# Rotary projection made once, halves of four heads in 64 rows each, the rotation read from the other half's rows

## The edit

The weights of four heads are put in another order of columns: first the first halves (16 columns) of the four heads, 64 columns, then the second halves. One product then leaves the first halves in rows 0 to 63 and the second halves in rows 64 to 127. The rotated product is no longer made on TensorE: VectorE multiplies the second halves by the sine rows into the first halves' rows and the other way round, in two instructions of 64 rows; the sine table holds the signs. The banks B5 and B6 alternate between halves. The DMAs that bring the parts back are split in two, 16 rows per head each. The order of VectorE's work is as before.

```diff
...
-STACK_DMAS = 10
+STACK_DMAS = 16
...
+        RAWKR = SC[:, 0:KC * 512].rearrange("p (k n) -> p k n", k=KC)
+        RAWQR = SC[:, KC * 512:KC * 512 + 512]
...
                     for j, part in enumerate((0, 0, 1) if side == 0 else (0, 1, 0)):
-                        sp.dma_start(dst[32 * j:32 * j + 32, :, :], rope_parts_d[side, part, :, :]
-                                     .rearrange("(s p) t -> p s t", p=32)).then_inc(stacked, 16)
+                        for e in range(2):
+                            sp.dma_start(dst[32 * j + 16 * e:32 * j + 16 * e + 16, :, :],
+                                         rope_parts_d[side, part, 64 * e:64 * e + 64, :]
+                                         .rearrange("(s p) t -> p s t", p=16)).then_inc(stacked, 16)
...
-                    pool.wait_ge(rope_parts, 2 * n + 2)
+                    pool.wait_ge(rope_parts, 3 * n + 3)
...
                     if rope:
-                        if u >= 2:
-                            pe.wait_ge(rope_parts, u)
+                        o = (B5, B6)[u // 2 % 2]
+                        if u >= 4:
+                            pe.wait_ge(rope_parts, 3 * (u // 2 - 1))
                         if side == 0:
-                            mm(B5, WQR[:, g, :], QC[:, cols], start=True, stop=True)
-                            yield t0 + (1.3 + 1.4 * u) * kf
-                            last = mm(B6, WQX[:, g, :], QC[:, cols], start=True, stop=True)
+                            last = mm(o, WQR[:, g, :], QC[:, cols], start=True, stop=True)
                         else:
-                            for w, o in ((WKR, B5), (WKX, B6)):
-                                if o is B6:
-                                    yield t0 + (1.4 + 1.4 * u) * kf
-                                for k in range(KC):
-                                    last = mm(o, w[:, k, g, :], XTB[:, k, cols], start=(k == 0), stop=(k == KC - 1))
+                            for k in range(KC):
+                                last = mm(o, WKR[:, k, g, :], XTB[:, k, cols],
+                                          start=(k == 0), stop=(k == KC - 1))
...
-                for w, o in ((WKR[:, :, :, :].rearrange("p k w n -> p (k w n)"),
-                              WKX[:, :, :, :].rearrange("p k w n -> p (k w n)")),
-                             (WQR[:, :, :].rearrange("p w n -> p (w n)"), WQX[:, :, :].rearrange("p w n -> p (w n)"))):
-                    w, o = (a.rearrange("p (h e d) -> p h e d", e=2, d=DR // 2) for a in (w, o))
-                    chain[0].go(ve.tensor_scalar(o[:, :, 0, :], w[:, :, 1, :], -1.0, None, ALU.mult))
-                    chain[0].go(ve.tensor_copy(o[:, :, 1, :], w[:, :, 0, :]))
+                for k in range(KC + 1):
+                    src, dst = (RAWQR, WQR[:, :, :]) if k == KC else (RAWKR[:, k, :], WKR[:, k, :, :])
+                    for e in range(2):
+                        chain[0].go(ve.tensor_copy(
+                            dst[:, :, 64 * e:64 * e + 64].rearrange("p w (s d) -> p w s d", s=G),
+                            src.rearrange("p (w s e d) -> p w s e d", w=4, s=G, e=2)[:, :, :, e, :]))
...
-                        ve.tensor_tensor(a, B5, COS[:, cols], ALU.mult).then_inc(rope_parts, 1)
+                        o = (B5, B6)[c]
+                        ve.tensor_tensor(a, o, COS[:, cols], ALU.mult).then_inc(rope_parts, 1)
                         yield t0 + (2.8 * n + 2.2) * k
-                        ve.tensor_tensor(b2, B6, SIN[:, cols], ALU.mult).then_inc(rope_parts, 1)
+                        for first, second in ((slice(0, 64), slice(64, 128)), (slice(64, 128), slice(0, 64))):
+                            ve.tensor_tensor(b2[first, :], o[second, :], SIN[second, cols],
+                                             ALU.mult).then_inc(rope_parts, 1)
...
-            "sinT": np.ascontiguousarray(np.tile(np.sin(ang).T, (4, 1)), np.float32),
+            "sinT": np.ascontiguousarray(np.concatenate([sin, -sin]), np.float32),
...
```

More of the change, by code:

```diff
@@ L182, in build @@
         WKR = sb("WKR", [P, KC, 4, P])
-        WKX = sb("WKX", [P, KC, 4, P])
         WQR = sb("WQR", [P, 4, P])
-        WQX = sb("WQX", [P, 4, P])
         WOB = sb("WOB", [P, KC, C])
@@ L567, in _ @@
             load(WQD[:, :], wqd)
-            load(WKR[:, :, :, :].rearrange("p k w n -> p k (w n)"), wkr.rearrange(kpn, p=P))
-            load(WQR[:, :, :].rearrange("p w n -> p (w n)"), wqr)
+            load(RAWKR, wkr.rearrange(kpn, p=P))
+            load(RAWQR, wqr)
             load(COS[:, :], cosT)
@@ L1055, in run @@
                     elif name == "project":
-                        pe.wait_ge(rope_parts, 8)
+                        pe.wait_ge(rope_parts, 12)
                         pe.wait_ge(lo_ready, 4)
@@ L1514, in tables @@
     ang = np.outer(np.arange(T, dtype=np.float32), inv)
-    ang = np.concatenate([ang, ang], -1)
+    cos, sin = (np.tile(f(ang).T, (4, 1)) for f in (np.cos, np.sin))
     rows = np.arange(32)
-    return {"cosT": np.ascontiguousarray(np.tile(np.cos(ang).T, (4, 1)), np.float32),
-            "sinT": np.ascontiguousarray(np.tile(np.sin(ang).T, (4, 1)), np.float32),
+    return {"cosT": np.ascontiguousarray(np.concatenate([cos, cos]), np.float32),
+            "sinT": np.ascontiguousarray(np.concatenate([sin, -sin]), np.float32),
             "delta8": (rows[:, None] % 8 == np.arange(8)[None, :]).astype(np.float32),
```

## What the kernel has to compute

```python
def _apply_rope(x, cos, sin):                 # x: (batch, head, token, 32)
    d2 = x.shape[-1] // 2
    x1, x2 = (x[..., :d2], x[..., d2:])
    rot = jnp.concatenate([-x2, x1], axis=-1)
    return x * cos[None, None, :, :] + rot * sin[None, None, :, :]

kv_c = rms_norm(x @ W_kv) * g_kv              # 64 wide
q_c = x @ W_q                                 # 128 wide
k_content, v, q_content = heads(kv_c @ W_kdec, 16), heads(kv_c @ W_vdec, 16), heads(q_c @ W_qdec, 16)
k_rope = _apply_rope(heads(x @ W_krope, 32), cos, sin)
q_rope = _apply_rope(heads(q_c @ W_qrope, 32), cos, sin)
q = jnp.concatenate([q_content, q_rope], axis=-1)
k = jnp.concatenate([k_content, k_rope], axis=-1)
out = softmax(causal(q @ k.T * 48 ** -0.5)) @ v
```

## Where the time went without the edit

| | us |
|---|---|
| median of 3 runs (lowest, highest) | 4666.96 (4666.56, 4667.02) |
| span of the profiled execution | 4658.7 |
| TensorE busy (matmuls) | 3565.0 (77%) |
| VectorE busy | 2906.1 (62%) |
| ScalarE busy | 1547.8 (33%) |
| GpSimd busy | 1382.0 (30%) |

### One profiled run, no edit

How to read it: one execution, slowest core, us unless ns; L and a number is a source line. 1 busy time by engine, 2 the same in 40 slices (tenths; PEclk the granted TensorE clock), 3 DMA queues, 4 the chain that set the end, 5 groups by cost and what they waited for, 6 DMA issues and landing times.

```text
span 4658.7 us, 57579 instructions
## 1 busy us (share of the span) xinstructions
PE 3565.0 (77%) x20618; PEld 1884.0 (40%) x20618; DVE 2906.1 (62%) x7506; ACT 1547.8 (33%) x3130; POOL 1382.0 (30%) x1580
## 2 busy tenths in 40 slices
PE   3668877788777887788776887778877788778876
PEld 2333434344434444344343443434444344434323
DVE  5635584865838566585656757486583865749437
ACT  1213333333323333233332333333333333323341
POOL 1321132332414223241323413233141422324214
PEclk8779988899888998899988998889998899989887
DMA  1012101121020210202102111112101121020200
GB/s 57 1 34 74 29 19 35 32 62 34 3 58 10 62 35 3 67 1 62 35 3 67 40 31 28 35 32 62 35 3 35 32 62 34 3 66 1 71 19 10
DMA packets 96911, 160.62 MB, mean 34 GB/s; under 512 B 13905, under 2 KB 33233, under 8 KB 95569
## 3 DMA queue, kind: packets, MB, share of 16 engines
q1 hardware_dynamic: 96592, 156.60, 13.0%
HBM read 81.05 MB, written 58.72 MB: 30 GB/s over the span
## 4 chain that ended last, share of the span: by engine, by line
PE 33%; DVE 27%; issue 17%; POOL 12%; ACT 5%; DMA 4%; SPq 1%; POOLq 0%; DVEq 0%; another core or an unknown queue 0%; ACTq 0%
DVE NM L1327 5%; POOL HQ L683 5%; PE PS L1032 5%; POOL SC L678 3%; PE PS L926 3%; DMA BIG<-content_parts_d 3%; PE PS L807 2%; PE PS L741 2%; PE PS L776 2%; DVE SC L1273 2%; DVE ST L1239 2%; PE PS L777 2%; PE PS L1037 2%; PE PS L759 2%; PE PS L1011 2%
## 5 line engine op out<-in xcount | busy, mean ns | idle before, releaser
L1086 ACT ACTIVATE BIG<-PS 128x512 f32<-128x512 f32 (+3 forms) x1536 | 701.2, 489 | 928.2 <-PE PS L777 925.3
L1327 DVE TENSOR_REDUCE NM<-PS 128x1 f32<-128x512 f32 (+3 forms) x1536 | 803.8, 549 | 126.1 <-PE PS L762 108.0
L759 PE MATMUL PS<-BIG 128*128 128x512 f16 (+3 forms) x1536 | 498.0, 355 | 302.9 <-DVE NM L1327 210.9
L776 PE MATMUL PS<-BIG 128*128 128x512 f16 (+3 forms) x1536 | 514.7, 342 | 132.0 <-ACT BIG L1086 50.3
L926 PE MATMUL PS<-WGU_hi,SC 128*128 128x352 f16 x2048 | 500.2, 339 | 79.8 <-DVE SC L1447 67.4
L678 POOL TENSOR_TENSOR SC<-SC 128x352 f16<-128x352 f32 x256 | 238.9, 933 | 926.2 <-DVE SC L1282 926.2
L777 PE MATMUL PS<-QX,KX 128*128 128x512 f16 (+3 forms) x1536 | 508.6, 338 | 0.0
L630 POOL TENSOR_SCALAR_AFFINE_SELECT BIG<-BIG 128x512 f32<-128x512 f32 x256 | 165.0, 645 | 894.0 <-ACT BIG L1086 892.9
L654 POOL TENSOR_TENSOR SC<-SC 128x512 f32<-128x512 f32 x128 | 162.1, 1266 | 815.1 <-DVE SC L1485 815.1
L683 POOL TENSOR_TENSOR HQ<-SC,BMH 128x352 f16<-128x352 f16 x512 | 391.4, 786 | 20.1
L759 PEld LDWEIGHTS PS<-BIG 128*128 128x128 f16 x1536 | 152.7, 101 | 583.7 <-DVE NM L1327 411.0
(11 more groups left out here) (188 smaller groups left out, 6214.6 us busy)
## 6 DMA issues: line engine op xcount, KB each, us to landing
BIG<-rope_parts_d SPq DMA_DIRECT2D x192, 256.0 KB, 3.8
rope_parts_d<-SC SPq DMA_DIRECT2D x128, 256.0 KB, 2.4
BIG<-content_parts_d SPq DMA_DIRECT2D x128, 128.0 KB, 5.4
XU<-n_L_attn_a_hidden_states SPq DMA_DIRECT2D x8, 1024.0 KB, 5.6
content_parts_d<-SC SPq DMA_DIRECT2D x64, 128.0 KB, 2.5
XV<-XU SPq DMA_DIRECT2D x8, 1024.0 KB, 4.8
out_y<-XV SPq DMA_DIRECT2D x8, 1024.0 KB, 4.5
content_parts_d<-CLQ SPq DMA_DIRECT2D x32, 128.0 KB, 2.6
```

The lines of the kernel that those rows point to most:

```text
L759: last = mm(o[:, 0:w], q[:, s, qt * P:(qt + 1) * P], kk[:, s, k0:k1], start=True, stop=not diagonal)
L776: mm(o[:, 0:q1 - q0], kk[:, s, kt * P:(kt + 1) * P], q[:, s, q0:q1], start=True, stop=False)
L1086: ac.activation(PT[:, n % 2, s, 0:q1 - q0], ring(u, kind)[:, 0:q1 - q0], ACT.Exp, scale=SCALE_B).then_inc(e_done, 1)
L1327: ve.tensor_reduce(out, o[:, 0:k1 - k0], AX.X, ALU.max, negate=True).then_inc(m_done, 1)
```

## Measured

Slower: a run takes 1.0% more time than it did.

The changed kernel takes 4717.86 us (median of 4 runs, 4702.62 to 4726.09), the kernel before in the same measurement 4666.99 us (4 runs, 4666.56 to 4670.19): a ratio of 1.0101, 95% interval 1.0083 to 1.0119. It is slower by about 1%, and its runs scatter more.

A forecast was written before the change was run, and what follows sets the result against it. TensorE (third phase's key side) and a loop of in-order engines (last phase) were taken to set the pace by turns. Minus 24 us, 8 times plus 0.25 and 8 times plus 1.8 us made minus 8 us: 4659 us, range 4615 to 4695.

The forecast's parts named there:

- the first phase's term: First phase's projection, taken as mostly loop already: plus 0.25 us by estimate, 8 times.
- The loop of in-order engines takes back most of TensorE's saving.: Projection: TensorE saves 165 us in all, but little reaches the end, as each half's loop grows from 5.0 to 5.6 us.
- Its rival: All four phases loop-paced: four times 0.61 less 0.87 us, 32 times, plus issues: plus 60 us, 4727 us; slower overall 0.28.
- Its term for the sine products: Part of the slower case, in every projection of all four phases: four times 0.61 us lost, 32 times.
- Each sine product costs the 0.61 us that one costs now.: VectorE in each half's loop: each 64-row sine product costs 0.61 us, as the whole 128-row one does now.
- In the second and third phases 1.5 us are won each time, as only the last loop costs 0.6 us.: Those projections: 0.87 us won at the first half, 1.2 us key side, 0.6 us lost; 16 times, minus 24 us.
- The fourth phase loses 1 us to the loops and 0.8 us to the DMA issues.: Last phase: longer loops cost about 1 us, added DMA issues 0.8 us; 8 times 1.8 us.
- the term for the issues: Last phase's end: three more DMA issues of 0.43 us ahead of the last transfer, 0.8 us of them counted.

## Review

### Why the prediction was wrong

The main cause: the rotation by the other half's rows takes two sine products of 64 rows where one of 128 rows stood, and both lie on the loop VectorE, GpSimd, ScalarE, VectorE that every half of a projection goes round. With one sine product in their place, the rest of the change kept, the kernel took 4640.0 us instead of 4717.9 us, 78 us less; two sine products put alone into the kernel before cost 73 us. Six more DMAs cost 33 us by the medians (4684.8 us without them; 20 us between the profiled executions). TensorE's saving is real: with one sine product and ten DMAs, it and the alternating banks left 4607.1 us against 4673.5 us, 66 us won; the saving alone is 33 us, by the run with each rotary product made twice (4751.0 us against 4717.9 us). Minus 66, plus 78, plus 33 is plus 45 us, the changed kernel's distance from those 4673.5 us; beside the changed kernel the kernel before took 4667.0 us, and the loss measured is 51 us.

The prediction was 4659 us, a small gain, with a range of 4615 to 4695 us. Term by term, forecast and then measured between the profiled executions: first phase plus 2 and plus 41.5 us; second and third phases minus 24 and minus 5.4 us; fourth phase plus 14.4 and plus 27.5 us, with the stretch before the first batch, which holds one such projection. So the first phase's term is the one that failed most, by 39.5 of 71 us.

- *The loop of in-order engines takes back most of TensorE's saving.* Right in kind. Its rival, by which the loop sets the pace in all four phases, 4727 us, came nearest to the measured time, in part by luck. Its term for the sine products, four times 0.61 us in 32 projections, is 78 us, as much as they cost; but it put what TensorE's saving and the banks win at 28 us and the DMA issues at 10 us, where 66 and 33 us were measured, and these two errors partly cancel.
- *Each sine product costs the 0.61 us that one costs now.* Mis-sized: from the cosine product to GpSimd's sum a half takes 2.22 us instead of 1.37 us, 0.85 us more. Each sine product begins only when the one in front has ended, so the overlap of about 0.08 us per instruction went too.
- *In the second and third phases 1.5 us are won each time, as only the last loop costs 0.6 us.* Measured are 0.3 us. The second phase's projection fell from 30.0 to 29.0 us. The third phase's key halves did come closer together, 5.73 us instead of 6.84 us, but its projection took 29.1 us in five of the first seven batches (28.1 us before) and 27.0 us in the two others. In the five, TensorE began at half clock, for which the prediction had no term, and the first step from half to half was 7.2 us instead of 6.2 us.

The granted clock over that first step of the third phase, after and then before (stretch, us, busy time of the engines, clock, DMA share, GB/s):

```profile
1692.50:1699.80 7.30, 5.61 (x12) 1.52 (x11) 3.94 (x6) 2.30 (x4) 2.42 (x2) 0.54 0.00 0
```
```profile
1668.00:1674.20 6.20, 4.41 (x14) 1.57 (x14) 3.09 (x4) 2.75 (x5) 2.42 (x2) 1.00 0.00 0
```

The clock stands at 0.54, mostly its lower level of 1.2 GHz, where it stood at 2.4 GHz before. The third phase also began at half clock in the kernel with TensorE's work put back, and in most batches with two sine products alone in the kernel before, so it is not simply less work inside the projection that brings it; what sets it off stayed open.

- *The first phase, mostly loop already, loses 0.25 us.* This is the step that failed most: it lost 6.2 us on average in batches 2 to 7. The projection took 1.8 us more, because all four of its loops count there: with one sine product in place of the two it was 3.3 us shorter (26.4 and 23.1 us), about four times 0.85 us, while TensorE's saving and the banks bring 1.5 us (24.6 us before, 23.1 us with one sine product and ten DMAs). The other 4.3 us lie outside the projection, which the prediction put at nothing without a reason. Ahead of it 2.0 us were lost. In batches 3 to 7, whose first phase follows the jump back of the loop over the batches, TensorE now stands still for 1.6 to 2.5 us about 5 us into the phase, for no wait that the profile shows; in batch 2, which enters that loop, it does not:

```profile
1376.14 0.21 PE PS L804
1376.35 2.19 issue
```

  This standstill is there in the kernels with a single rotary product, with sixteen or ten DMAs, and in none of the three kernels that make two; its cause stays open. Behind the projection another 2.3 us were lost, and there 39.9 us instead of 30.7 us ran at half clock. That the clock cost them is not shown: with one sine product only 33.4 us ran at half clock there, and the stretch was still 1.6 us longer than before.
- *The fourth phase loses 1 us to the loops and 0.8 us to the DMA issues.* The loops were right (24.7 to 25.8 us); the term for the issues was too small, as the stretch behind the projection grew by 2.4 us, from 12.0 to 14.4 us, three times the term. All three added issues counted in full, 1.4 us, and the last transfer landed later as well.
- *TensorE idles more and its clock falls* was not among the prediction's steps. It happened (988 us at half clock, then 1228 us), but as the main cause it does not fit: with each rotary product made twice the half clock went down to 1111 us and the time up to 4751.0 us, and with one sine product and ten DMAs the half clock was 1095 us and the time 66 us below that of the kernel before. How much of the 78 us goes through the clock was not separated: with one sine product the half clock was 92 us shorter too.

### What to carry to other kernels

Work taken from one engine is won only as far as the next loop of in-order engines allows; work out that loop for every phase, with all that the change adds to it, before the saving is counted. Before an instruction is split over rows, look up what fewer rows cost: here a VectorE product of 64 rows took as long as one of 128, and on the chain it also lost the overlap with its neighbours. Count each further DMA ahead of a barrier with its whole issue time: here three of them put 1.4 us on the chain, and the last transfer took 0.85 us longer to land.

### What the runs showed of the hardware that was not expected

- A VectorE product of 64 rows by 512 columns took 688 ns, one of 128 rows 681 ns; crossing to the other 64 rows, it started 0.03 us after the end of its predecessor, where a product on the same rows had followed by 0.61 us from start to start.
- The granted clock of TensorE over the first step of the third phase's projection was 1.00 before the change and 0.54 after it in the batch shown, behind the same work of attention A; in the changed kernel a projection of that phase that began at half clock took 29.1 us, one at full clock 27.0 us.
- TensorE stood still for about 2 us at the same place in each of batches 3 to 7, without a wait in the profile, in every kernel that makes one rotary product and in none that makes two.
